# Graph attention followed by 30 feed-forward steps: negated maxima, row sums from a column of ones, two-half statistics, wide scores, and the input normalised by ScalarE

### What does this kernel compute?

```python
def gnn(h, adj, W, a):                       # h = layernorm(x), no weights
    Wh = (h @ W).reshape(B, N, 4, 64)
    s_src = einsum('bnhd,hd->bnh', Wh, a[:, :64])
    s_dst = einsum('bnhd,hd->bnh', Wh, a[:, 64:])
    e = s_src[:, :, None, :] + s_dst[:, None, :, :]
    e = where(e > 0, e, 0.2 * e)
    e = where(adj != 0, e, -inf)
    alpha = nan_to_num(softmax(e, axis=2), nan=0.0)
    return elu(einsum('bijh,bjhd->bihd', alpha, Wh).reshape(B, N, 256))

def ffn(h, ln_w, ln_b, W, b):
    for _ in range(30):
        h = h + 0.01 * tanh(h)
        h = h * sigmoid(h)
        h = layernorm(h) * ln_w + ln_b
        h = h @ W.T + b
    return h

x = x + gnn(layernorm(x), adj, W_g, a)
x = x + ffn(layernorm(x), ln_w, ln_b, W, b)
```

### Which lines change?

In the attention the masking pass writes negated scores and takes their minimum, so that the leaky slope is applied with `min` and the bias of the exponential is ready in one operation on four elements in place of two. The exponentials are taken with scale -1 and without an accumulator. The row sums come from TensorE, as a 65th column of ones beside each head's 64 features; VectorE takes their reciprocals at the top of the slot, and scales the product in the same slot behind the leaky pass. The factor `rnorm` is computed by a tensor-by-tensor operation in place of a scalar one. `bn_stats` runs once over two interleaved halves, without `bn_aggr`, with its constants scaled to sums (`EPS * C`, `ROOT`). The normalised input is written by ScalarE from a scale and an offset. The four score matmuls of a half, 16 rows by 256 columns, become two of 128 rows by 512 columns, in which rows 16 to 127 are zeros written once. The stage after it reads `x_mean` in place of `x_mv`; nothing else of it changes.

```diff
-        lr = sb("lr", [16, 2, 2, N], F32R)
-        rh = sb("rh", [16, 2, HEADS, N], F32R)
-        mx = sb("mx", [P, 2, HEADS])
-        mxl = sb("mxl", [P, 2, HEADS])
+        lr = sb("lr", [P, 2, 2, N], F32R)
+        rh = sb("rh", [P, 2, HEADS, N], F32R)
+        neg_mx = sb("neg_mx", [P, 2, HEADS])
...
-        wh = flat[:, 0:Q].rearrange("p (g i c) -> p g i c", g=GBODY, i=NB)
+        wh = flat[:, 0:GBODY * NB * HEADS * (DH + 1)].rearrange("p (g i h d) -> p g i h d", g=GBODY, i=NB,
+                                                                h=HEADS)
...
-        ps_o = ps[:, 5, :]
+        ps_o = ps[:, 5, 0:HEADS * (DH + 1)].rearrange("p (h d) -> p h d", h=HEADS)
...
-            nc.gpsimd.memset(eps_t[:], EPS).then_inc(s_id, 1)
-            nc.gpsimd.memset(gain_t[:], GAIN).then_inc(s_id, 1)
+            nc.gpsimd.memset(eps_t[:], EPS * C).then_inc(s_id, 1)
+            nc.gpsimd.memset(gain_t[:], GAIN * ROOT).then_inc(s_id, 1)
             nc.gpsimd.memset(avg[:], 1.0 / C).then_inc(s_id, 1)
-            nc.gpsimd.memset(eps_sum[:], EPS * C).then_inc(s_id, 1)
-            pool.wait_ge(s_id, 12)
+            nc.gpsimd.memset(lr[:].bitcast(F32), 0.0).then_inc(s_id, 1)
+            nc.gpsimd.memset(rh[:].bitcast(F32), 0.0).then_inc(s_id, 1)
+            nc.gpsimd.memset(wh, 1.0).then_inc(s_id, 1)
...
-                        last = nc.gpsimd.tensor_tensor(rh[:, r, h], lr[:, r, 1].bitcast(F32),
+                        last = nc.gpsimd.tensor_tensor(rh[0:16, r, h], lr[0:16, r, 1].bitcast(F32),
                                                        head_rows[:, h:h + 1].to_broadcast([16, N]), ALU.mult)
...
-                    for h in range(HEADS):
-                        last = nc.tensor.matmul(ps_e[:, h // 2, (h % 2) * N:(h % 2 + 1) * N],
-                                                lr[:, r, 0, i * P:(i + 1) * P], rh[:, r, h],
+                    for a in range(HEADS // 2):
+                        last = nc.tensor.matmul(ps_e[:, a], lr[:, r, 0, i * P:(i + 1) * P],
+                                                rh[:, r, 2 * a:2 * a + 2].rearrange("p h n -> p (h n)"),
                                                 start=True, stop=True)
                     last.then_inc(s_e, 1)
...
-                            last = nc.tensor.matmul(ps_o[:, i * C + h * DH:i * C + (h + 1) * DH],
-                                                    ets[:, r, h, jb], wh[:, g4, jb, h * DH:(h + 1) * DH],
+                            last = nc.tensor.matmul(ps_o[:, h], ets[:, r, h, jb], wh[:, g4, jb, h],
                                                     start=(jb == 0), stop=(jb == NB - 1))
...
-                    freed(act, s_rcp, k * HBODY + s - 3)
                     for h in range(HEADS):
                         last = nc.scalar.activation(em[:, s % ER, h], em[:, s % ER, h], ACT.Exp,
-                                                    bias=nmx[:, r, h:h + 1],
-                                                    accum_out=rs[:, s % 4, h:h + 1])
+                                                    bias=nmx[:, r, h:h + 1], scale=-1.0)
                     last.then_inc(s_exp, 1)
+                if live(-7) and j % 2 == 1:
+                    g = (j + 7) // 2
+                    r = g % 2
+                    act.wait_ge(s_goff, k * GBODY + g + 1)
+                    freed(act, s_hnp, k * GBODY + g - 1)
+                    for i in range(NB):
+                        last = nc.scalar.activation(hn[:, r, i], xin[:, r, i], ACT.Identity,
+                                                    bias=g_off[:, r, i:i + 1], scale=g_rstd[:, r, i:i + 1])
+                    last.then_inc(s_hn, 1)
...
-                    nc.scalar.activation(wh[:, g % GBODY], ps_wh[:, :, 0:C], ACT.Copy)
+                    nc.scalar.activation(wh[:, g % GBODY, :, :, 0:DH],
+                                         ps_wh[:, :, 0:C].rearrange("p i (h d) -> p i h d", h=HEADS), ACT.Copy)
...
+            n = step(V.tensor_scalar(gw[:, :, 0:C], gw[:, :, 0:C], ROOT, None, ALU.mult))
...
             def slot(k, j, live):
                 g0, h0 = k * GBODY, k * HBODY
+                if live(4):
+                    s = j - 4
+                    dve.wait_ge(s_o, h0 + s + 1)
+                    freed(dve, s_rn, h0 + s - 1)
+                    V.reciprocal(rcp[:, s % 2], ps_o[:, :, DH]).then_inc(s_rcp, 1)
                 if live(0):
 
                     s, r = j, j % 2
                     dve.wait_ge(s_e, h0 + s + 1)
                     freed(dve, s_te, h0 + s - ER + 1)
-                    freed(dve, s_mxl, h0 + s - 1)
+                    freed(dve, s_nmx, h0 + s - 1)
                     dve.sem_inc(passed["dve"], 1)
                     for h in range(HEADS):
                         last = V.tensor_tensor_reduce(out=em[:, s % ER, h],
                                                       in0=ps_e[:, h // 2, (h % 2) * N:(h % 2 + 1) * N],
-                                                      in1=mask[:, s % NB], scale=1.0, scalar=-3e38,
-                                                      op0=ALU.add, op1=ALU.max, accum_out=mx[:, r, h:h + 1])
+                                                      in1=mask[:, s % NB], scale=-1.0, scalar=3e38,
+                                                      op0=ALU.add, op1=ALU.min, accum_out=neg_mx[:, r, h:h + 1])
                     last.then_inc(s_ttr, 1)
                 if live(4):
 
                     s = j - 4
+                    dve.wait_ge(s_rcp, h0 + s + 1)
+                    freed(dve, s_att, h0 + s - 3)
+                    V.tensor_tensor(rnorm[:, s % 4], rcp[:, s % 2],
+                                    has_edge[:, s % NB:s % NB + 1].to_broadcast([P, HEADS]),
+                                    ALU.mult).then_inc(s_rn, 1)
+                if live(0):
+                    s, r = j, j % 2
+                    dve.wait_ge(s_ttr, h0 + s + 1)
+                    freed(dve, s_exp, h0 + s - 1)
+                    V.scalar_tensor_tensor(nmx[:, r], neg_mx[:, r], SLOPE, neg_mx[:, r], ALU.mult,
+                                           ALU.min).then_inc(s_nmx, 1)
+                    e_rows = em[:, s % ER].rearrange("p h n -> p (h n)")
+                    V.scalar_tensor_tensor(e_rows, e_rows, SLOPE, e_rows, ALU.mult, ALU.min).then_inc(s_l, 1)
+                if live(4):
+                    s = j - 4
                     i, g4 = s % NB, (s // NB) % GBODY
-                    dve.wait_ge(s_o, h0 + s + 1)
                     dve.wait_ge(s_rn, h0 + s + 1)
                     freed(dve, s_x1, g0 + s // NB - GBODY + 1)
-                    V.tensor_tensor(att[:, g4, i].rearrange("p (h d) -> p h d", h=HEADS),
-                                    ps_o[:, i * C:(i + 1) * C].rearrange("p (h d) -> p h d", h=HEADS),
+                    V.tensor_tensor(att[:, g4, i].rearrange("p (h d) -> p h d", h=HEADS), ps_o[:, :, 0:DH],
                                     rnorm[:, s % 4].unsqueeze(2).to_broadcast([P, HEADS, DH]),
                                     ALU.mult).then_inc(s_att, 1)
-                if live(0):
-                    s, r = j, j % 2
-                    e_rows = em[:, s % ER].rearrange("p h n -> p (h n)")
-                    dve.wait_ge(s_ttr, h0 + s + 1)
-                    V.scalar_tensor_tensor(mxl[:, r], mx[:, r], SLOPE, mx[:, r], ALU.mult,
-                                           ALU.max).then_inc(s_mxl, 1)
-                    V.scalar_tensor_tensor(e_rows, e_rows, SLOPE, e_rows, ALU.mult, ALU.max).then_inc(s_l, 1)
-                    dve.wait_ge(s_mxl, h0 + s + 1)
-                    freed(dve, s_exp, h0 + s - 1)
-                    V.tensor_scalar(nmx[:, r], mxl[:, r], -1.0, None, ALU.mult).then_inc(s_nmx, 1)
                 if live(-3) and j % 2 == 1:
 
                     g = (j + 3) // 2
@@ -708,21 +723,13 @@
                     V.tensor_tensor(sd[:, :, 1:8:6].bitcast(F32R),
                                     ps_wh[:, :, C:C + SD].rearrange("p i (a h) -> p i a h", a=2),
                                     sd[:, :, 0:8:6], ALU.subtract).then_inc(s_sdl, 1)
-                if live(1):
-                    s = j - 1
-                    dve.wait_ge(s_exp, h0 + s + 1)
-                    freed(dve, s_rn, h0 + s - 1)
-                    V.reciprocal(rcp[:, s % 2], rs[:, s % 4]).then_inc(s_rcp, 1)
                 if live(-7) and j % 2 == 1:
 
                     g = (j + 7) // 2
                     r = g % 2
                     dve.wait_ge(s_grs, g0 + g + 1)
-                    freed(dve, s_hnp, g0 + g - 1)
-                    for i in range(NB):
-                        last = V.tensor_scalar(hn[:, r, i], xin[:, r, i], g_mv[:, r, i, 0:1],
-                                               g_rstd[:, r, i:i + 1], ALU.subtract, ALU.mult)
-                    last.then_inc(s_hn, 1)
+                    V.scalar_tensor_tensor(g_off[:, r], g_st[:, r, :, 1], -1.0, g_rstd[:, r], ALU.mult,
```

(114 more changed lines are left out.)

3 lines of the change are left out of this document (removed).

### What does the profiler show before the change?

How to read it: one execution, slowest core, us unless ns; L and a number is a source line. 1 busy time by engine, 2 the same in 40 slices (tenths; PEclk the granted TensorE clock), 3 DMA queues, 4 the chain that set the end, 5 groups by cost and what they waited for, 6 DMA issues and landing times.

```text
span 4579.8 us, 107029 instructions
## 1 busy us (share of the span) xinstructions
PE 4382.3 (96%) x36300; PEld 4268.9 (93%) x36300; DVE 4403.5 (96%) x9464; ACT 3625.5 (79%) x5378; POOL 3677.0 (80%) x2704
## 2 busy tenths in 40 slices
PE   7898897999999998999999989999999899999998
PEld 6777786999999998999999989999999899999998
DVE  7999998999999999999999999999999999999999
ACT  5777775788888876888888868888888688888886
POOL 4676665788888886888888868888888688888886
PEclk9999997999999999999999999999999899999999
DMA  1222223000000001000000020000000100000001
GB/s 57 70 69 69 72 69 112 9 0 0 0 0 0 0 9 64 0 0 0 0 0 0 0 73 0 0 0 0 0 0 0 37 0 0 0 0 0 0 0 37
DMA packets 87702, 85.51 MB, mean 19 GB/s; under 512 B 4720, under 2 KB 87536, under 8 KB 87664
## 3 DMA queue, kind: packets, MB, share of 16 engines
q1 hardware_dynamic: 87664, 85.08, 5.9%
HBM read 51.51 MB, written 33.55 MB: 19 GB/s over the span
## 4 chain that ended last, share of the span: by engine, by line
PE 81%; DVE 11%; issue 6%; POOL 1%; DVEq 1%; ACT 0%; DMA 0%; SPq 0%; POOLq 0%; ACTq 0%
PE ps L488 57%; PE ps L506 19%; PE ps L519 3%; DVE x_sb L678 3%; DVE nmx L703 1%; DVE x_st L739 1%; PE ps L435 1%; DVE g_st L748 1%; DVE hn L723 1%; DVE mxl L698 1%; DVE state L813 1%; DVE state L784 1%; DVE neg L731 0%; PE ps L470 0%; DVE st L803 0%
## 5 line engine op out<-in xcount | busy, mean ns | idle before, releaser
L379 POOL TENSOR_TENSOR state<-state,th 128x1024 f32<-128x1024 f32 x960 | 2313.3, 2410 | 499.7 <-ACT th L613 499.7
L488 PE MATMUL ps<-w_hi,g_hi 128*128 128x256 f32 x7680 | 2230.3, 290 | 2.8 <-DVE g_lo L793 2.8
L488 PE MATMUL ps<-w_lo,g_hi 128*128 128x256 f32 x7680 | 2144.8, 279 | 0.0
L488 PE MATMUL ps<-w_hi,g_lo 128*128 128x256 f32 x7680 | 2141.7, 279 | 0.0
L813 DVE SCALAR_TENSOR_TENSOR state<-ps,rstd,c_bc 128x256 f32<-128x256 f32 x3840 | 1585.8, 476 | 122.8 <-POOL rstd L372 112.1
L593 ACT ACTIVATE g_hi<-ps 128x1024 fp32r<-128x1024 f32 x960 | 988.7, 1030 | 699.2 <-PE ps L506 699.2
L488 PEld LDWEIGHTS ps<-w_hi,g_hi 128*128 128x128 f32 x7680 | 1455.7, 190 | 3.2 <-DVE g_lo L793 3.2
L488 PEld LDWEIGHTS ps<-w_lo,g_hi 128*128 128x128 f32 x7680 | 1458.1, 190 | 0.0
L488 PEld LDWEIGHTS ps<-w_hi,g_lo 128*128 128x128 f32 x7680 | 1453.6, 189 | 0.0
L803 DVE BATCH_NORM_STATS2 st<-state 128x6 f32<-128x512 f32 x1920 | 1256.5, 697 | 0.0
L506 PE MATMUL ps<-ident,state 128*128 128x128 f32 x7680 | 1017.8, 276 | 91.9 <-issue 56.0
(11 more groups left out here) (81 smaller groups left out, 2847.5 us busy)
## 6 DMA issues: line engine op xcount, KB each, us to landing
xin<-in_x SPq DMA_DIRECT2D x64, 256.0 KB, 2.7
xres<-in_x SPq DMA_DIRECT2D x64, 256.0 KB, 2.6
x_scratch<-xres SPq DMA_DIRECT2D x64, 256.0 KB, 2.2
x_sb<-x_scratch SPq DMA_DIRECT2D x32, 512.0 KB, 8.7
out<-x_sb SPq DMA_DIRECT2D x32, 512.0 KB, 2.9
gw<-in_L_gnn_W SPq DMA_DIRECT2D x1, 256.0 KB, 2.6
a_bc<-in_L_gnn_a SPq DMA_DIRECT2D x1, 256.0 KB, 4.0
adj_i<-in_adj SPq DMA_DIRECT2D x1, 256.0 KB, 4.3
```

The costliest lines, as they stand in the source:

```text
L379: nc.gpsimd.tensor_tensor(state[:, u], state[:, u], th[:, j % TR], ALU.add).then_inc(f_u, 1)
L488: last = nc.tensor.matmul(ps[:, q + t // 2, t % 2 * C:(t % 2 + 1) * C], g[:, r, t, c], w[:, c], start=(n == 0), stop=(n == len(parts) - 1))
```

### How fast was the old version?

| | before |
|---|---|
| time, median of 3 runs | 4581.24 us |
| time of the profiled execution | 4581.57 us |
| span of its core | 4579.8 us |
| DVE busy, 50 to 700 us (650.00 us) | 645.33 us |
| PE busy, 50 to 700 us | 587.59 us |
| ACT busy, 50 to 700 us | 498.24 us |
| POOL busy, 50 to 700 us | 444.23 us |
| granted TensorE clock, 50 to 700 us | 0.95 |
| DVE busy, 760 to 4580 us (3820.00 us) | 3674.45 us |
| PE busy, 760 to 4580 us | 3715.07 us |
| granted TensorE clock, 760 to 4580 us | 0.99 |

### Faster or slower?

New time over old: 1.0377, so slower.

The changed kernel takes 4754.56 us (median of 4 runs, 4750.37 to 4755.55), against 4581.66 us before: a ratio of 1.0377, 95% interval 1.0359 to 1.0395. That is 173 us slower. The profiled execution has a span of 4753.4 us.

The account below looks back on a forecast made before the run. A serial loop of VectorE and TensorE was to bound the attention: 3.35 + 3.55 + 2 x 2.00, 10.9 us per graph, 11.2 with clock. That adds 6 us over 64 graphs, plus some 3 at the start: 4588 us, range 4515 to 4650.

Parts of the forecast that it names:

- The direction to which it gave the largest chance, slower: Whole kernel: slower than before by over 0.2%, given a chance of 0.46.
- What VectorE is relieved of will not set the pace, since the order closes a serial loop: Attention: VectorE's remaining work does not become the period, because product and VectorE's main sequence no longer overlap.
- The estimate of 8.1 to 8.6 us of VectorE work left per graph: Attention: what VectorE keeps after losing the one-operand four-element pass, aggregations, normalisation and part of the statistics.
- The length of the loop: Attention, per graph: 3.35 + 3.55 + 2 x 2.00 us, 10.9 us at full clock.
- The small operations, counted at 0.15 us together: VectorE's slot, between masking and leaky pass: a 0.15 us term in the 3.35 us from reciprocal to scaled product.
- a four-element pass of 1.23 us: VectorE's slot before the change: a one-operand pass whose 1.23 us the change was to take away.
- The clock, 0.3 us per graph: Attention: TensorE's slow stretches, so far partly hidden in idle time, now lie in the loop, about 0.3 us more.
- The kernel before at about 11.1 us per graph: Attention before the change: a pair of slots, one graph, takes about 11.1 us, the base of the comparison.
- The wide scores save 0.16 us: TensorE's scores in the attention, made wide: about 0.5 us in place of 0.66.
- The feed-forward steps stay as they are: Stage after the attention, 83% of the time: no change in its time.
- The zeros and ones written at the start, 3 us: Start of the kernel: writing these constants may add some 3 us.
- The strongest way to the other side, 4505 us if the loop overlapped: Attention: with more overlap than counted, TensorE's 9.5 us of work sets a period near 9.9 us; kernel about 4505 us.

### Why was the prediction wrong?

The main cause of the slowdown is the order in VectorE's slot. The reciprocal of the row sums waits at the top of a slot for TensorE's product, that product waits for the scaling of the product before, and the scaling stands behind the masking and the leaky pass. Product and VectorE's sequence run one after the other. With all the new operations kept and only the scaling moved ahead of the leaky pass, the kernel took 4524.2 us in place of 4754.6; with the reciprocal moved down to the scaling instead, 4535.0 us; and the same order put into the kernel before, without any of the new operations, made it 4692.9 us in place of 4583.4.

The prediction gave 4588 us with a range of 4515 to 4650, and 4754.56 us lies outside. The direction to which it gave the largest chance, slower, is the one that came; the size did not. VectorE works in slots, one for each half of a graph; in the even ones GpSimd makes the multiplications that build the right side of the scores. Point by point:

- **What VectorE is relieved of will not set the pace, since the order closes a serial loop.** This was right, and it is what the two reorderings and the loop in the old kernel show. The estimate of 8.1 to 8.6 us of VectorE work left per graph held too: with the scaling moved up VectorE was busy 515.5 of 600 us at 9.84 us per graph, 8.5 us.
- **The length of the loop: this is the step that failed.** The prediction counted 3.35 us of VectorE's sequence, from the reciprocal to the end of the scaling, in an odd slot, and 3.55 us in an even one, where it took TensorE's other work for the longer side; with a product of 2.00 us in each that is 10.9 us per graph, and 11.2 us with 0.3 us for the clock. Measured were 3.50 us and 2.19 us for the product's part in the odd slot, 5.15 and 2.81 us in the even one, 13.65 us per graph. In the even slot it was in most cases VectorE that was late, and not TensorE: from 150 to 630 us the product began within 0.2 us of the end of the scaling in 28 of 36 even slots, and the scores ahead of it were done 0.59 us before the scaling on average. Of the 2.45 us that were missing, 1.57 lie in the small operations and the leaky pass, 0.48 in the clock, both below, and 0.4 in small terms: an odd slot at full clock took 5.65 us, so two of them 11.3 us against 10.9, mostly since a product took 2.16 us from the end of one scaling to the next reciprocal and not 2.00.
- **The small operations, counted at 0.15 us together.** The prediction saw a four-element pass of 1.23 us, whose removal it took for a gain, and counted the factor and its neighbour at 0.15 us. But of the 1.23 us all but some 0.15 were a wait, not work, and such waits stayed. In the changed kernel the factor of four elements per row took 1.43 us on average in the even slots, beside GpSimd's multiplications, and 0.16 us in the odd ones, without them; the leaky pass behind it took 1.64 and 1.22 us. The kernel before had waits of this kind too (667 ns on average for its factor, 613 for its four-element pass), but there neither stood between the wait for a product and its scaling. When the factor was left out of the changed kernel, the next operation with two SBUF inputs took 755 ns in place of 155. At full clock, which the added transposes of the next point gave, the even slot fell from 7.22 to 6.41 us when GpSimd's multiplications were cut to one column; with the 0.76 us that the factor still waited there, contention is worth about 1.57 us per graph, of which the 0.76 are worked out and not run. The hand-over from the reciprocal to the masking pass took 0.37 us where some 0.1 was counted. The Trainium skill, GPSIMD Engine Reference, section Specifications, says that GpSimd's SBUF interfaces are shared with VectorE, with contention for instructions in a 2-port mode or with two SBUF inputs; the trace agrees, with 1.48 us against 0.16 for one such operation. By it, writing the factor as a tensor-by-tensor operation could not have taken it out of GpSimd's way.
- **The clock, 0.3 us per graph.** The granted clock of the attention went from 0.95 to 0.86, where a product took 3.48 us, in a stretch with a granted clock of 0.56, against 2.00. With eight useless transposes per half in TensorE's idle time the granted clock was 1.00, the product's part of the even slot 2.18 us in place of 2.81, and the kernel 51 us faster. The clock is worth 0.78 us per graph where 0.3 was counted, and it followed the idle time that the loop made: with the scaling moved ahead of the leaky pass it was 1.00 too. The Trainium skill, TensorE: Matmul & The Clock Gate, section The HAM clock gate, says that activity releases the throttle; the trace agrees, 0.86 with the loop and 1.00 with the added work.
- **The kernel before at about 11.1 us per graph.** That was the period of a stretch at full clock; the mean is 11.40 us, so the forecast compared a changed kernel with slow stretches to one without them; that made it about 19 us too high, against the other errors.
- **The wide scores save 0.16 us.** The two wide matmuls took 0.73 us, as the four did. Alone in the kernel before they gave 4576.8 us in place of 4585.8, 0.2% less.
- **The feed-forward steps stay as they are.** They did not: 3829.2 us from the first load to the end, in place of 3801.1, with the same code. This is 28 of the 173 us, and its cause is open. It was there in all eight kernels with the change (3828 to 3832 us, whatever the order in the attention), and not in the kernel before, nor in it with the loop (3800.0) or with the wide scores (3799.9). Putting back the addresses of the stage's tiles (3828.9 us) or the numbers of its semaphores (3830.1 us), each alone, changed nothing. The parts not tried alone are the ones column, the statistics, the input normalised by ScalarE, the negated maxima and the places of the instructions.
- **The zeros and ones written at the start, 3 us.** They took no time: TensorE's first transposes began at 8.42 us in place of 8.29, as they waited for the last weight transfer.
- **The strongest way to the other side, 4505 us if the loop overlapped.** The mechanism was real, at 9.84 us per graph, but it needs another order: with the scaling ahead of the leaky pass the kernel took 4524.2 us, and with the reciprocal behind it 4535.0 us.

The attention, per graph, took 11.40 us before and 9.84 us with the change and the scaling moved up; with the scaling behind the leaky pass it is about 11.3 us at full clock and without contention (worked out, not run), 12.87 us with the contention, and 13.65 us with the lower clock too. The gain that was there, 1.56 us per graph, was turned into a loss by an order.

### What carries over to other kernels?

When an operand moves to another engine, follow each wait around until it comes back to its start, and add what stands between: an operation that gets a new producer can close a loop which no engine's busy time shows, and moving one instruction ahead of a long one can be worth more than all the work that was removed. A four-element operation of a microsecond was here a wait of all but 0.15 us; look for what runs beside such a one before its removal is counted, since the wait goes to the next operation of its kind. A stage that falls idle can also lose its clock, so idle time that a loop adds should be priced with the slow rate of the engine that waits.

### What did the runs show of the hardware that was not expected?

- Work added to an idle TensorE made the kernel faster: eight transposes per half, granted clock 0.86 to 1.00, 4754.6 to 4703.5 us.
- VectorE and GpSimd slow each other in both directions. While VectorE ran its leaky pass at 1.64 us, GpSimd's addition of 128 x 512 took 2.25 us; with the scaling moved up the two took 1.22 and 1.28 us.
- TensorE's matmuls of the unchanged stage ran at another pace. In the grouped lines of the kernel before and of the kernel after, from 1000 to 4500 us, fewer of them fit into the same time (count, then busy us, mean ns):

```profile
L488 PE MATMUL ps<-w_hi,g_hi 128*128 128x256 f32 x7138 | 2073.1, 290 | 0.0
```

```profile
L484 PE MATMUL ps<-w_hi,g_hi 128*128 128x256 f32 x7087 | 2080.7, 294 | 0.0
```

7138 against 7087 is 0.7%, and so is 28 of 3801 us. In a stretch from 2000 us on they started 113 to 118 ns apart before and mostly 120 ns apart after, at a granted clock of 1.00 in both. No run here explains it.
